# Second graph layer of a GNN: node scores computed turned, from pairs of tiles, and the split of the projection's weights moved behind them

## The chip, the cores and the metric

The kernel runs on one core of one Trainium2 chip. The metric is device time in microseconds from start to end of one execution. All times here are of that core.

## The reference, cut to what matters

The whole program is a graph layer, a feed-forward layer, an attention graph layer and a mixture of experts. The change touches only the start of the attention layer:

```python
def _L1_gnn_ref(h, W, a_l, a_r, src, dst):      # h: 2500 x 1024, already layer-normed
    z = jnp.einsum('ni,hif->nhf', h, W)          # 4 heads of 256
    el = jnp.einsum('nhf,hf->nh', z, a_l)
    er = jnp.einsum('nhf,hf->nh', z, a_r)
    e = jax.nn.leaky_relu(el[src] + er[dst], NEG_SLOPE)
    m = jax.ops.segment_max(e, dst, num_segments=N)
    ...
```

So each node needs eight scores (four `el`, four `er`) and a projected row `z` of 1024. The scores don't need `z`: they are products of `h` with `W` times `a`, which an earlier stage has already made (`g.att`, 1024 x 16: eight columns in a high and a low part).

## The kernel before, in words

2500 nodes are padded to NT = 20 tiles of P = 128 nodes; a row of 1024 is KD = 8 chunks of 128. Float32 accuracy is reached with two fp32r parts of each operand, a high part (`hi`, a rounded copy) and a low part (`lo`, the rest).

`stage_attention` (L1028) begins with a scoring phase. For each of the 20 tiles:

- ScalarE normalises the tile in place (L1185), all twenty tiles of them.
- TensorE turns it with eight 128x128 transposes into PSUM (`turn_tile`, L1100). Two pairs of PSUM banks take turns: even tiles go to `turned`, odd ones to `z`.
- ScalarE copies the turned tile to `hi` (`high`, L1174), and VectorE subtracts to get `lo` (`low`, L1232).
- TensorE multiplies (`score_tile`, L1111): the turned tile, 128x128, is the stationary operand, and the 16 columns of `g.att` stream through. That is 8 chunks x 2 parts = 16 products, each with a new stationary operand. The result is 128 nodes x 16.
- VectorE copies and adds the parts to `g.scores` (L1256, L1257).

TensorE's order is written out: turn tile s+1, then score tile s.

In the same phase the weights of the projection arrive. SyncE loads one 512 KB chunk at a time into `zout` (L1067), two in flight, each waiting until the chunk two before it was split. ScalarE rounds a chunk to `w_hi` (L1179), between its other work for tiles 2 to 9, and GpSimd subtracts to get `w_lo` (L1082).

When all scores are kept, SyncE stores `el` to DRAM (L1069), and GpSimd gathers it by edge with 352 indirect DMAs (L1086), in batches of 32. TensorE turns tile 0 once more and starts on the projection (`z_product`, L1130: 960 products of 128x128 by 128x512). The first Z_FIRST = 160 of them come before the first mask chunk; the others are spread between the 352 mask chunks (L1151, L1153), each of which needs its batch of gathered scores (parts on VectorE L1264 and L1265, turned by TensorE L1141, copied by ScalarE L1206). VectorE takes the largest of each mask chunk (L1271). VectorE's small constants (L1239 to L1248, ending in `pick_ready`, for which ScalarE and TensorE wait before the projection) are made at the start of the stage.

The stage ends with VectorE's L1296, and the next stage (`stage_second_graph`) needs its output.

## Time and profile before

| what | us |
|---|---|
| median of 3 runs | 3203.46 |
| lowest and highest run | 3192.63, 3204.07 |
| the profiled execution, its own time | 3201.89 |
| its span, first to last instruction | 3200.1 |
| TensorE busy | 2847.9 (89%) |
| VectorE busy | 2476.7 (77%) |
| ScalarE busy | 1584.2 (50%) |
| GpSimd busy | 1667.4 (52%) |
| mean granted TensorE clock | 0.937 of full speed |

The span starts with the first instruction. The profiled execution took 1.8 us more than its span, and 1.6 us less than the median. The share of busy time is a mean over all stages: the change lies in one stretch of some 100 us, from 1178 to 1287 us, and is read from the timeline there. A granted clock of 1.00 is TensorE's level of 2.4 GHz and 0.50 the level of 1.2 GHz. "Start" in a timeline row is the start of the first of the instructions that the row merges.

### The profile page before, as it was taken

To read this page: it belongs to the slowest core of one execution; us is meant where nothing else is said; L and a number is where in the kernel's file an instruction comes from. 1 tells how busy PE (TensorE), PEld (TensorE's weight loads), DVE (VectorE), ACT (ScalarE), POOL (GpSimd) and SP (SyncE) were. 2 spreads that over 40 slices of the span, in tenths; PEclk is the share of its full clock that TensorE was granted. 3 is DMA by queue.
4 is the path that set the end of the run, shared out by engine and by line. 5 is a ranking of instruction groups with operands and counts; after the bars stand their busy time and mean duration, and the time that the engine had idled before them with its cause. 6 is when DMAs were issued, how large, how long until landed. Compare 5 with 4: busy or idle time off the path is not lost. (4 is left out here: it accounts for less than half of the span.)

```text
span 3200.1 us, 50381 instructions
## 1 busy us (share of the span) xinstructions
PE 2847.9 (89%) x13830; PEld 2231.5 (70%) x13830; DVE 2476.7 (77%) x5359; ACT 1584.2 (50%) x3067; POOL 1667.4 (52%) x1481
## 2 busy tenths in 40 slices
PE   4999969999987999898989899999999596399997
PEld 3788734444446779776777688888888485388886
DVE  8656679999987663377777899999999785477775
ACT  3565623333334434233333577777777352166564
POOL 1788756666654651677774444444444221043433
PEclk9999989999998985899999899999999798599999
DMA  4333589999980030111111677777778551499997
GB/s 180 114 100 94 174 304 353 349 353 348 351 286 20 37 122 27 29 22 22 22 22 22 204 260 262 260 260 260 261 260 262 183 193 76 171 281 299 285 295 196
DMA packets 193611, 609.63 MB, mean 191 GB/s; under 512 B 41979, under 2 KB 51570, under 8 KB 189758
## 3 DMA queue, kind: packets, MB, share of 16 engines
q0 software_dynamic: 135040, 429.23, 42.3%
q1 hardware_dynamic: 58430, 178.63, 15.8%
q8 instruction: 74, 1.21, 0.2%
q14 instruction: 67, 0.55, 0.1%
HBM read 522.69 MB, written 84.86 MB: 190 GB/s over the span
## 5 line engine op out<-in xcount | busy, mean ns | idle before, releaser
L649 POOL DMA_INDIRECT g_rows<-z_rows,edge_src x704 | 706.8, 1004 | 595.3 <-PE g_totals L1423 305.3
L1086 POOL DMA_INDIRECT shared<-el_rows,edge_src x352 | 335.0, 952 | 172.6 <-issue 107.0
L690 ACT ACTIVATE g_scaled_hi<-g_rows,edge_weight_sorted 128x1024 fp32r<-128x1024 f32 x176 | 202.7, 1152 | 351.9 <-DMA g_rows<-z_rows,edge_src 348.7
L704 PE MATMUL g_sums<-g_rows,g_share 128*128 128x512 f32 x704 | 332.3, 594 | 22.6 <-DMA g_rows<-z_rows,edge_src 22.6
L1416 PE MATMUL g_sums<-g_rows,g_share 128*128 128x256 f32 x1408 | 350.1, 392 | 0.0
L321 POOL DMA_INDIRECT edge_list<-payload,row_i x196 | 261.6, 1335 | 126.3 <-DVE row_i L526 59.0
L1368 ACT ACTIVATE g_scaled_hi<-g_rows,g_factor 128x256 fp32r<-128x256 f32 x704 | 299.9, 496 | 7.5 <-DMA g_rows<-z_rows,edge_src 2.9
L1492 DVE SCALAR_TENSOR_TENSOR g_scaled_lo<-g_rows,g_factor,g_scaled_hi 128x256 fp32r<-128x256 f32 x704 | 293.5, 478 | 1.3 <-ACT g_scaled_hi L1368 1.1
L1416 PEld LDWEIGHTS g_sums<-g_rows,g_share 128*128 128x128 f32 x1408 | 256.4, 192 | 27.9
L1271 DVE TENSOR_REDUCE t_largest<-t_masked 128x4 f32<-128x512 f32 x352 | 231.4, 685 | 52.9 <-PE t_masked L1153 46.7
L725 DVE SCALAR_TENSOR_TENSOR g_scaled_lo<-g_rows,edge_weight_sorted,g_scaled_hi 128x1024 fp32r<-128x1024 f32 x176 | 225.6, 1282 | 43.7 <-ACT g_scaled_hi L690 40.0
L2066 POOL DMA_INDIRECT out_dram<-e_y_out,sorted_token x56 | 111.0, 1982 | 239.9 <-ACT e_y_out L2145 178.0
L704 PEld LDWEIGHTS g_sums<-g_rows,g_share 128*128 128x128 f32 x704 | 133.4, 190 | 123.1 <-issue 107.9
L735 DVE TENSOR_TENSOR x_all<-x_all,g_sums 128x1024 f32 x176 | 213.2, 1212 | 0.4 <-DVE x_all L735 0.4
L1454 DVE TENSOR_TENSOR x_all<-x_all,g_sums 128x1024 f32 x176 | 213.5, 1213 | 0.0
L709 PEld LDWEIGHTS g_sums<-g_scaled_hi,g_goes 128*128 128x128 f32 x352 | 65.8, 187 | 172.9 <-DVE g_scaled_lo L725 165.1
L709 PE MATMUL g_sums<-g_scaled_hi,g_goes 128*128 128x512 f32 x352 | 157.5, 447 | 32.4 <-DVE g_scaled_lo L725 31.1
L1200 ACT ACTIVATE t_apart<-iota,t_minus_place 128x128 fp32r<-128x128 f32 x352 | 125.8, 398 | 108.7 <-PE t_masked L1153 107.9
L1151 PE MATMUL t_masked<-t_never,t_apart 128*128 128x512 f32 x352 | 147.8, 420 | 23.2 <-DVE t_largest L1271 14.5
L1406 PEld LDWEIGHTS g_of_edge<-g_node,g_comes 128*128 128x128 f32 x704 | 93.5, 193 | 73.4 <-ACT g_comes L1350 51.9
L1420 PE MATMUL g_sums<-g_scaled_lo,g_goes 128*128 128x512 f32 x352 | 144.5, 491 | 0.0
L166 PE MATMUL e_hidden<-e_hi,e_w_hi 128*128 128x256 f32 x448 | 128.1, 286 | 18.3 <-DVE e_lo L2169 18.2
(390 smaller groups left out, 7720.0 us busy)
## 6 DMA issues: line engine op xcount, KB each, us to landing
e_raw<-in_L_ffn_rw_dram SPq DMA_DIRECT2D x56, 1024.0 KB, 7.5
g_rows<-z_rows,edge_src POOLq DMA_INDIRECT x704, 5.6
z_rows<-z_zout SPq DMA_DIRECT2D x20, 512.0 KB, 3.2
x_rows<-x_all SPq DMA_DIRECT2D x20, 512.0 KB, 2.6
z_rows<-t_zout SPq DMA_DIRECT2D x20, 512.0 KB, 2.7
s_x<-x_rows SPq DMA_DIRECT2D x20, 512.0 KB, 7.0
xn_rows<-s_rows SPq DMA_DIRECT2D x10, 1024.0 KB, 4.8
z_x<-in_x_dram SPq DMA_DIRECT2D x19, 512.0 KB
```

The costliest lines, as they stand in the source:

```text
L321: pool.indirect_dma_start(out=g.lists[k], out_offset=bass.IndirectOffsetOnAxis(ap=row_i[0:EP, c:c + 1], axis=0), in_=payload[0:EP, c, :], ...
L649: pool.indirect_dma_start(out=r.rows[:, slot, :], out_offset=None, in_=table, in_offset=bass.IndirectOffsetOnAxis(ap=g.src[:, i * GT + q:i ...
L704: nc.tensor.matmul(sums[:, k, h, :], share[:, k, :], r.rows[:, k * GT, h * HALF:(h + 1) * HALF], start=True, stop=False)
L709: mm = nc.tensor.matmul(sums[:, k, h, :], goes[:, k, :], part[:, m, h * HALF:(h + 1) * HALF], start=False, stop=n == 1)
L725: v.scalar_tensor_tensor(out=scaled_lo[:, m, :], in0=r.rows[:, k * GT + 1, :], scalar=g.weight[:, bass.ds(it.i * GT + 1, 1)], in1=scaled_h ...
L735: v.tensor_tensor(to, to, sums[:, it.buf(4)].rearrange("p h n -> p (h n)"), ALU.add).then_inc(added, 1)
L1086: pool.indirect_dma_start(out=g.edge_el[:, n, :], out_offset=None, in_=g.el, in_offset=bass.IndirectOffsetOnAxis(ap=g.src[:, n:n + 1], axi ...
L1271: v.tensor_reduce(largest[:, q, :], masked[:, n % 3, :].rearrange("p (h n) -> p h n", h=HEADS), AX.X, ALU.max).then_inc(taken, 1)
L1368: ins = s.activation(scaled_hi[:, m, cols], r.rows[:, k * GT + 1, cols], ACT.Copy, scale=factor[:, k, 1, h:h + 1])
L1416: t.matmul(sums[:, m, h // 2, h % 2 * HF:(h % 2 + 1) * HF], share[:, m, h, :], r.rows[:, k * GT, h * HF:(h + 1) * HF], start=False, stop=F ...
L1454: v.tensor_tensor(to, to, sums[:, m].rearrange("p h n -> p (h n)"), ALU.add).then_inc(added, 1)
L1492: ins = v.scalar_tensor_tensor(out=scaled_lo[:, m, cols], in0=r.rows[:, k * GT + 1, cols], scalar=factor[:, k, 1, h:h + 1], in1=scaled_hi[ ...
```

## The change

- Scores are computed turned. Tiles are taken in pairs (GT = 2, ten pairs). `hi` and `lo` of a pair go into `pair_hi` and `pair_lo`, of 256 nodes each. The stationary operand is now the 16 columns of `g.att`, and 256 nodes stream through: 16 products for a pair, with a 16 x 256 result. VectorE copies it out (`keep_scores`), and TensorE turns it back with two small transposes (`turn_scores`), all into one bank. After the last pair VectorE copies and adds everything in two instructions.
- Even tiles are now normalised by VectorE, odd ones by ScalarE.
- The weights are loaded by eight loads without waits, to the place where `w_lo` will be. `pair_hi` and `pair_lo` lie where `w_hi` will be. So the split comes behind the last score: ScalarE rounds in four instructions of two chunks, VectorE subtracts in eight, in place. GpSimd does nothing in it.
- VectorE's small constants, and with them `pick_ready`, come behind the split.

```diff
-        w_hi, w_lo = sb("w_hi", [P, KD, D], F32R), sb("w_lo", [P, KD, D], F32R)
+        high_at = nc.sbuf_base
+        w_hi = sb("w_hi", [P, KD, D], F32R)
+        low_at = nc.sbuf_base
+        w_lo = sb("w_lo", [P, KD, D], F32R)
+        w_raw = nc.alloc_sbuf_tensor_at("t_w_raw", [P, KD, D], F32, offset=low_at)
+        pair_bytes = 2 * 4 * KD * GT * P
+        pair_hi = nc.alloc_sbuf_tensor_at("t_pair_hi", [P, 2, KD, GT * P], F32R, offset=high_at)
+        pair_lo = nc.alloc_sbuf_tensor_at("t_pair_lo", [P, 2, KD, GT * P], F32R, offset=high_at + pair_bytes)
...
+        PAIRS, SC = NT // GT, 4 * HEADS
+        score_rows = zout[0:SC, :, 0:GT * P]
...
         def _(sp):
             for c in range(KD):
-                at_least(sp, w_low, c - 1)
-                sp.dma_start(zout[:, c % 2, :].rearrange("p (h f) -> p h f", h=HEADS), w_rows[c]).then_inc(w_in[c % 2], 16)
-            sp.wait_ge(scores_kept, NT)
+                sp.dma_start(w_raw[:, c, :].rearrange("p (h f) -> p h f", h=HEADS), w_rows[c]).then_inc(w_in[c // 2], 16)
+            sp.wait_ge(scores_done, 1)
...
         def _(pool):
-            for c in range(KD):
-                pool.wait_ge(w_in[c % 2], 16 * (c // 2 + 1))
-                pool.wait_ge(w_high, c + 1)
-                q.tensor_tensor(w_lo[:, c, :], zout[:, c % 2, :], w_hi[:, c, :].bitcast(F32),
-                                ALU.subtract).then_inc(w_low, 1)
...
             def turn_tile(n, count):
-                pe.wait_ge(xn_ready, NT if count >= NT else n + 1)
+                if count < NT:
+                    pe.wait_ge((xn_even, xn_odd)[n % 2], n // 2 + 1)
...
+            def score_pair(i):
+                k = i % 2
+                pe.wait_ge(hi_ready, GT * (i + 1))
+                pe.wait_ge(lo_ready, GT * (i + 1))
+                at_least(pe, scores_kept, i - 1)
                 for c in range(KD):
-                    for m, part in enumerate((hi, lo)):
-                        mm = t.matmul(masked[:, k, 0:4 * HEADS], part[:, k, c, :], g.att[:, c, :],
+                    for m, part in enumerate((pair_hi, pair_lo)):
+                        mm = t.matmul(masked[0:SC, k, 0:GT * P], g.att[:, c, :], part[:, k, c, :],
                                       start=c == 0 and m == 0, stop=c == KD - 1 and m == 1)
                 mm.then_inc(scores_ready, 1)
+            def turn_scores(i):
+                pe.wait_ge(scores_kept, i + 1)
+                for q in range(GT):
+                    n = GT * i + q
+                    tr = t.transpose(row_bank[:, n * SC:(n + 1) * SC], score_rows[:, i % 2, q * P:(q + 1) * P],
+                                     g.ident[0:SC, 0:SC])
+                tr.then_inc(turned_back, 1)
+
+            for i in range(PAIRS + 2):
+                if i < PAIRS:
+                    turn_tile(GT * i, GT * i)
+                    turn_tile(GT * i + 1, GT * i + 1)
+                if 1 <= i <= PAIRS:
+                    score_pair(i - 1)
+                if i >= 2:
+                    turn_scores(i - 2)
...
+                if n == 0 and h == 0 and part == 0:
+                    pe.wait_ge(w_high, c // 2 + 1)
+                    pe.wait_ge(w_low, c + 1)
...
-            pe.wait_ge(w_low, KD)
+            turn_tile(0, NT)
+            pe.wait_ge(scores_done, 1)
             pe.wait_ge(pick_ready, 1)
-            turn_tile(0, NT)
...
+            normed(1)
+            for i in range(PAIRS):
+                high(GT * i, GT * i)
+                if i + 1 < PAIRS:
+                    normed(GT * (i + 1) + 1)
+                high(GT * i + 1, GT * i + 1)
+            act.wait_ge(scores_ready, PAIRS)
+            for k in range(KD // 2):
+                act.wait_ge(w_in[k], 32)
+                s.copy(w_hi[:, 2 * k:2 * k + 2, :], w_raw[:, 2 * k:2 * k + 2, :]).then_inc(w_high, 1)
...
+            def normed(n):
+                v.tensor_scalar(g.x_all[:, n, :], g.x_all[:, n, :], rstd[:, n:n + 1], nmr[:, n:n + 1], ALU.mult,
+                                ALU.add).then_inc(xn_even, 1)
+            def keep_scores(i):
+                dve.wait_ge(scores_ready, i + 1)
+                at_least(dve, turned_back, i - 1)
+                v.tensor_copy(score_rows[:, i % 2, :], masked[0:SC, i % 2, 0:GT * P]).then_inc(scores_kept, 1)
+            dve.wait_ge(rstd_ready, 1)
+            normed(0)
+            for i in range(PAIRS):
+                low(GT * i, GT * i)
+                if i + 1 < PAIRS:
+                    normed(GT * (i + 1))
+                low(GT * i + 1, GT * i + 1)
+                if i:
+                    keep_scores(i - 1)
+            keep_scores(PAIRS - 1)
+            dve.wait_ge(turned_back, PAIRS)
+            back = row_bank[:, 0:NT * SC].rearrange("p (t s) -> p t s", t=NT)
+            st.link(v.tensor_copy(g.scores[:], back[:, :, 0:2 * HEADS]))
+            v.tensor_tensor(g.scores[:], g.scores[:], back[:, :, 2 * HEADS:SC], ALU.add).then_inc(scores_done, 1)
+            for c in range(KD):
+                dve.wait_ge(w_high, c // 2 + 1)
+                dve.wait_ge(w_in[c // 2], 32)
+                v.tensor_tensor(w_lo[:, c, :], w_raw[:, c, :], w_hi[:, c, :].bitcast(F32), ALU.subtract).then_inc(w_low, 1)
             v.tensor_scalar(minus_place[:], g.place[:], -1.0, None, ALU.mult)
```

## Rows read from the trace of the kernel before

**Rows 1.** Busy by stretch: us, PE, PEld, DVE, ACT, POOL, PEclk, DMA, GB/s

```profile
1225.00:1280.00 55.00, 55.00 (x265) 55.00 (x263) 17.09 (x33) 21.38 (x20) 0.00 (x0) 0.50 0.00 1
```

**Rows 2.** Timeline of one tile in the scoring phase (start, duration, engine, line)

```profile
1188.08 1.97 PE L1100 MATMUL t_turned<-ident,x_all 128*128 128x128 f32 x8
...
1189.70 0.36 PE L1111 MATMUL t_masked<-att_parts,t_hi 128*128 128x16 f32 x1
...
1193.11 1.97 PE L1100 MATMUL t_z<-ident,x_all 128*128 128x128 f32 x8
```

**Rows 3.** Timeline from the last score to the projection and the gather

```profile
1282.28 0.17 DVE L1256 COPY shared<-t_masked 128x8 f32<-128x8 f32 x1 [3.05 <-PE t_masked L1111]
...
1284.14 1.01 ACT L1174 CAST t_hi<-t_turned 128x1024 fp32r<-128x1024 f32 x1 [7.48 <-PE t_turned L1100]
...
1285.19 1.22 DVE L1232 TENSOR_TENSOR t_lo<-t_turned,t_hi 128x1024 fp32r<-128x1024 f32 x1 [2.54 <-ACT t_hi L1174]
...
1286.56 0.77 PE L1130 MATMUL t_z<-t_w_hi,t_hi 128*128 128x512 f32 x1 [2.49 <-DVE t_lo L1232]
...
1290.41 0.98 POOL L1086 DMA_INDIRECT shared<-el_rows,edge_src  x1 [65.66 <-DMA el_rows<-shared]
```

**Rows 4.** Timeline of the shared expert's router, 256 rows streamed past 16 columns, full clock

```profile
2542.79 0.28 PE L1657 MATMUL s_logits<-s_hi,s_rw_parts 128*16 128x256 f32 x1
...
2544.64 1.04 PE L1610 MATMUL s_turned<-ident,s_rows 128*128 128x128 f32 x8
...
2545.43 0.48 PE L166 MATMUL s_y<-s_w_hi,s_h_hi 128*128 128x512 f32 x1
```

**Rows 5.** Timeline of the start of the stage

```profile
1178.84 0.34 DVE L1239 TENSOR_SCALAR t_minus_place<-edge_place 128x352 f32<-128x352 f32 x1
1178.96 2.37 ACT L1185 ACTIVATE x_all<-x_all,t_nmr,t_rstd 128x1024 f32<-128x1024 f32 x2 [0.56 <-DVE t_nmr L1237]
...
1180.12 0.49 DVE L1248 TENSOR_SCALAR t_never<-ident 128x128 fp32r<-128x128 f32 x3
```

**Rows 6.** VectorE's 128x1024 tensor-scalar from and to SBUF (ns: min/median/max)

```profile
L563 DVE TENSOR_SCALAR quant<-raw,scale x8: 732/736/971, 153.4 to 268.1; 128x1024 f32<-128x1024 f32 x8
```

**Rows 7.** Timeline: its result copied out and turned back

```profile
2681.21 0.36 ACT L1708 COPY s_kept<-s_logits 16x256 f32<-16x256 f32 x1 [1.01 <-PE s_logits L1658]
...
2681.62 1.40 PE L1631 MATMUL s_turned<-ident,s_kept 16*128 16x16 f32 x20 [0.45 <-ACT s_kept L1708]
```

**Rows 8.** Busy by stretch, where TensorE's clock rises, and where it doesn't

```profile
1038.30:1041.70 3.40, 3.40 (x13) 3.01 (x13) 1.15 (x3) 2.06 (x3) 0.34 (x1) 0.51 0.00 0
1041.70:1045.00 3.30, 3.30 (x18) 2.71 (x18) 1.63 (x2) 1.01 (x2) 2.08 (x1) 0.99 0.00 0
2734.80:2738.20 3.40, 3.40 (x18) 3.40 (x18) 3.40 (x4) 0.00 (x0) 0.00 (x0) 0.50 0.00 0
```

**Rows 9.** Timeline of TensorE in the first stretch of rows 8

```profile
1038.16 1.78 PE L846 MATMUL f_turned<-ident,f_rows 128*128 128x128 f32 x8 [2.08 <-DVE f_lo L978]
1039.59 0.78 PE L859 MATMUL f_h<-f_t,f_hi 128*128 128x512 f32 x1
```

**Rows 10.** Timeline: the first layer's weights, loaded and split in the same way

```profile
2.31 3.02 SPq L263 DMA_DIRECT2D w_raw<-in_L_gnn_W_dram  x4
...
19.12 1.90 ACT L399 CAST w_hi<-w_raw 128x2048 fp32r<-128x2048 f32 x1 [0.62 <-DMA w_raw<-in_L_gnn_W_dram]
...
28.32 4.62 DVE L481 TENSOR_TENSOR w_lo<-w_raw,w_hi 128x1024 fp32r<-128x1024 f32 x4
```

**Rows 11.** Timeline of the first mask chunk

```profile
1332.55 1.06 PE L1141 MATMUL t_row_bank<-ident,t_el_parts 128*64 128x128 f32 x4 [4.62 <-DVE t_el_parts L1265]
...
1334.28 0.79 PE L1151 MATMUL t_masked<-t_never,t_apart 128*128 128x512 f32 x1 [0.67 <-ACT t_el_rows L1206]
```

**Rows 12.** Busy by stretch, just behind the first mask chunk

```profile
1335.00:1345.00 10.00, 9.40 (x38) 7.25 (x36) 5.72 (x11) 3.98 (x10) 7.56 (x9) 0.81 0.06 2
```

**Rows 13.** The page's group of TensorE's products in plain float32, 256 columns

```profile
L1416 PE MATMUL g_sums<-g_rows,g_share 128*128 128x256 f32 x1408 | 350.1, 392 | 0.0
```

More of the change, by code:

```diff
@@ L1045, in stage_attention @@
         masked, row_bank = a.psum("t_masked", [P, 3, HALF]), a.psum("t_row_bank", [P, HALF])
[L1046 removed]
+        PAIRS, SC = NT // GT, 4 * HEADS
+        score_rows = zout[0:SC, :, 0:GT * P]
+        w_in = [sem(f"w_in{k}") for k in range(KD // 2)]
+        xn_even, xn_odd = sem("xn_even"), sem("xn_odd")
         el_in = [sem(f"el_in{b}") for b in range(NB)]
         stored = [sem(f"stored{k}") for k in range(2)]
[L1049 removed]
+        (w_high, w_low, std_ready, rstd_ready, turned_back, scores_done, turned_ready, hi_ready, lo_ready, scores_ready,
          scores_kept, el_stored, apart_ready, pick_ready, parts_ready, rows_turned, rows_ready, masked_ready,
          taken, z_ready, z_kept, v_done) = (sem(n) for n in (
[L1052 removed]
+             "w_high w_low std_ready rstd_ready turned_back scores_done turned_ready hi_ready lo_ready scores_ready "
              "scores_kept el_stored apart_ready pick_ready parts_ready rows_turned rows_ready masked_ready "
@@ L1171, in high @@
                 act.wait_ge(turned_ready, count + 1)
-                at_least(act, scores_ready, min(count - 1, NT))
-                at_least(act, z_ready, 2 * (count - NT - 1))
-                s.copy(hi[:, n % 2].rearrange("p k n -> p (k n)"),
-                       bank_of(count)[:].rearrange("p h n -> p (h n)")).then_inc(hi_ready, 1)
-            def weight(c):
-                act.wait_ge(w_in[c % 2], 16 * (c // 2 + 1))
-                s.copy(w_hi[:, c, :], zout[:, c % 2, :]).then_inc(w_high, 1)
+                if count < NT:
+                    at_least(act, scores_ready, n // GT - 1)
+                    s.copy(pair_hi[:, n // GT % 2, :, n % GT * P:(n % GT + 1) * P],
+                           bank_of(count)[:].rearrange("p h (c n) -> p (h c) n", n=P)).then_inc(hi_ready, 1)
+                else:
+                    at_least(act, z_ready, 2 * (n - 1))
+                    s.copy(hi[:, n % 2].rearrange("p k n -> p (k n)"),
+                           bank_of(count)[:].rearrange("p h n -> p (h n)")).then_inc(hi_ready, 1)
+            def normed(n):
+                s.activation(g.x_all[:, n, :], g.x_all[:, n, :], ACT.Identity, bias=nmr[:, n:n + 1],
+                             scale=rstd[:, n:n + 1]).then_inc(xn_odd, 1)
             s.activation(std[:], g.node_mv[:, :, 1], ACT.Sqrt, bias=g.eps[:, 0:1]).then_inc(std_ready, 1)
             act.wait_ge(rstd_ready, 1)
-            for n in range(NT + 1):
-                if n < NT:
-                    s.activation(g.x_all[:, n, :], g.x_all[:, n, :], ACT.Identity, bias=nmr[:, n:n + 1],
-                                 scale=rstd[:, n:n + 1]).then_inc(xn_ready, 1)
-                if n:
-                    high(n - 1, n - 1)
-                if 2 <= n < 2 + KD:
-                    weight(n - 2)
+            normed(1)
[8 more added lines that the diff above has]
+                s.copy(w_hi[:, 2 * k:2 * k + 2, :], w_raw[:, 2 * k:2 * k + 2, :]).then_inc(w_high, 1)
             def keep(j):
@@ L1249, in _ @@
             ins.then_inc(pick_ready, 1)
-            for n in range(NT + 1):
-                if n < NT:
-                    low(n, n)
-                if n:
-                    m = n - 1
-                    dve.wait_ge(scores_ready, m + 1)
-                    st.link(v.tensor_copy(g.scores[:, m, :], masked[:, m % 2, 0:2 * HEADS]))
-                    v.tensor_tensor(g.scores[:, m, :], g.scores[:, m, :], masked[:, m % 2, 2 * HEADS:4 * HEADS],
-                                    ALU.add).then_inc(scores_kept, 1)
             def parts(b):
```

22 lines of the change are left out of this document (8 added, 14 removed).

## The prediction

> **What bounds the kernel now.** I read the page's shares first: TensorE is busy 89% of the span at a mean clock of 0.937, so most stages are TensorE's and hold the full clock. The table of 40 slices has its long stretch of half clock in slices 15 and 16. A table by stretch shows what lies there [rows 1]: from 1225 to 1280 us TensorE is busy without a gap, at PEclk 0.50, while VectorE and ScalarE have a third or less. It is the scoring phase, and TensorE at half clock is its bound.
>
> One tile there [rows 2]: its eight transposes take 1.62 us to the first product, the sixteen products 3.41 us to the next tile's transposes. So a tile costs 5.03 us and a product 0.213 us, although only 16 columns stream: the new 128x128 stationary operand of each product is what takes the time. Twenty tiles are 100.6 us.
>
> After the last score [rows 3] VectorE copies at 1282.28 (I call this moment T), `high` starts at 1284.14, `low` at 1285.19, the projection at 1286.56. From these rows one `high` gives to the next step 1.05 us after its start, one `low` 1.37 us after it; and the projection starts at T + 4.28, the gather at T + 8.13.
>
> **The change, part by part.**
>
> *Products.* A pair now takes 16 products where two tiles took 32, and the router does just such ones: 16 products of 256 rows past 16 or 8 columns in 1.85 us, 0.116 each, at the full clock, with 0.79 us for the eight transposes behind them [rows 4]. At half clock I take twice the product's 256-column time, 0.213 us: the same as an old product, so 3.41 us for a pair where there were 6.82. With two sets of transposes (2 x 1.62) and the two small ones back, a pair costs TensorE 6.9 us at half clock, and 2 x 0.79 + 1.87 + 0.26 = 3.7 us at the full one. It was 10.06.
>
> *Other engines in a pair.* Normalising was 20 times ScalarE, two of them in 2.37 us [rows 5], 1.13 to 1.24 each; now ten are VectorE's, a tensor-scalar from SBUF to SBUF with 0.74 us, up to 0.97 when slow [rows 6]. ScalarE has 2 x 0.91 + 1.13 = 2.95 us in a pair. VectorE has two `low` of 1.15, one normalising and one copy of 16 x 256. The nearest row to that copy is ScalarE's with 0.36 us; turning back costs 1.40 / 20 = 0.07 us per transpose plus some 0.1 us of start, so I take 0.13 each [rows 7]. VectorE: 2 x 1.15 + 0.64 + 0.30 = 3.24 us. The tiny copies and adds at L1256 and L1257 go, and cost nothing now: TensorE covers them. At half clock TensorE is thus the bound, 6.9 us per pair. At the full clock no engine fills the pair; a loop through all of them does, over two pairs: `low` of an odd tile 1.34, second turn of a pair 0.82, products 1.87, turning back 0.26, the next turn 1.07, `high` 0.91, normalising 1.13, `high` 1.05, and so to `low` again: 8.45 us, or 4.23 per pair. (0.82 is 0.79 with a semaphore, 1.07 is 1.04 with one.) With VectorE at 0.97 for the normalising it is 4.3.
>
> *Which clock?* Before, the clock stayed at 0.50 with TensorE fully occupied. In the first feed-forward stage it rose at 1041.7 after 1.4 us of transposes and 2.1 us of long products at half clock [rows 8, 9]. From 2734.8 to 2738.2 products whose time went to their stationary operand left it at 0.50 although TensorE was busy throughout [rows 8]. The new pair, at half clock, is 3.2 us of transposes and 3.4 us of products that stream for all their time, with no gap: much nearer to the first case. I take it that the clock rises behind the first pair, and stays. The Trainium skill speaks against it: "TensorE: Matmul & The Clock Gate", Part 4 (PE-mode transpose), says that the full clock does not engage for transposes. Half of TensorE's time in the new pair is transposes, so by that rule the phase would stay at half clock and the total be the first rival's, 3175 us. Rows 9 do not contradict the rule, as products followed there.
>
> *The phase.* It starts at 1178.96 [rows 5]. The first pair: normalising 0.80, turning 2.04 (1.97 and a semaphore [rows 2]), `high` 1.05, `low` 1.15, VectorE's next normalising 0.80, then two turns 3.24 and the products 3.77 with their result: 12.8 us. Nine pairs at 4.23 follow, less 1.9 for the last, before whose products nothing is turned (2 x 0.82 + 0.26): 36.2. The last score is ready at 1178.96 + 49.0 = 1228.0, call it T'. At half clock it is 8 x 6.9 + 3.4 = 58.6 instead of 36.2, T' = 1250.4. T was 1282.28: the phase gives 54.3 us, or 31.9 at half clock.
>
> *The weights.* Before, split and loads lay beside the scores and cost nothing; that cover is gone. The loads themselves stay hidden: in the first stage four loads of 1 MB, issued from 2.31 us, had all landed when the last cast began at 19.12 [rows 10], and here 4 MB have 49 us. The split: the first cast of two chunks 1.95 us, then VectorE's eight subtractions, 2 x 4.62 = 9.24 us (four in 4.62), which hide ScalarE's other three casts (1.90 each, 5.7 us) [rows 10]. Then VectorE's constants up to `pick_ready`, 1.77 us (1178.84 to 1180.61) [rows 5], for which ScalarE's `high` of tile 0 and TensorE wait: they were free before, and are now on the path. With 1.05 for `high` and 1.37 for `low` the projection starts at T' + 15.4, where it was T + 4.28: 11.1 us lost. The sixteen waits added in the first projection half are passed already; between nothing and 1 us, I take 0. GpSimd's eight subtractions go and gain nothing, as it only waited for the stored scores.
>
> *The gather.* It started at T + 8.13, behind two VectorE instructions of some 0.36 us and the store. Now 0.42 us for the last pair's copy, 0.4 for turning back and 0.7 for a copy and an addition over 20 tiles stand ahead of the store, estimated from rows 7 and from the small instructions of rows 5: T' + 9.3, 1.2 us more. What of the 11.1 us reaches the end? Before, TensorE had done its 160 early products 4.62 us ahead of the first batch of scores, at 1327.93, and the first mask chunk came at 1334.28, T + 52.0 [rows 11]. Now the batch is there at T' + 9.3 + 42.1 = T' + 51.4, and TensorE is through its 160 products at T' + 15.4 + 41.4 = T' + 56.8: it no longer waits. The first chunk comes at T' + 58.5, so 6.5 us are lost, and 4.6 us were covered by the old wait. Behind that wait the clock was 0.81 over ten microseconds [rows 12], 1.9 us of products at half clock, which I take as saved (between 0 and 1.9). From there on TensorE sets the pace as before, with the gather further ahead, so the shift is carried to the end of the stage, and by the stages behind it to the end.
>
> *Sum*: -54.3 + 6.5 - 1.9 = -49.7 us, against the profiled execution's own 3201.89, which is 1.6 us under the median: 3152 us.
>
> **The rivals.**
>
> 1. *The clock stays at half in the scoring phase.* For it: it was so before, the other row of rows 8, and the rule above. Against it: rows 9, and that new products stream for all their time. -31.9 + 4.6 = -27.3: 3175 us.
> 2. *The clock rises late, or falls back between pairs*, as TensorE would idle 0.5 us of each 4.23 at the full clock. Each pair at half clock costs 2.6 us: 3155 to 3172 us.
> 3. *Slower: the new products are no fp32r ones in their cost.* Plain float32 products of 256 columns took 350.1 / 1408 = 0.249 us apart [rows 13], 2.1 times the router's 0.116. At half clock that is 0.45 us, a pair 3.2 + 7.2 + 0.3 = 10.8 us, the phase some 110 us against 103.3, and with 4.6 to 6.5 us behind it 3213 to 3215 us. The sign turns at 0.37 us per product. Against it: operands and router row are fp32r.
> 4. *The gather sets the pace of the attention loop throughout.* Then only its 1.2 us are lost behind the scores, and the end is 3149 us. For it: TensorE waited for the first batch [rows 11]. Against it: the gather starts 1.2 us later than before, the projection 11.1 us, so its lead only grows.
>
> **How the numbers follow.** Forecast 0.58, with 3144 to 3160 for its unknown costs (cycle 4.0 to 4.8 per pair, a clock that rises up to two pairs later, the 1.9 us); rival 1 0.28, 3167 to 3181; rival 2 0.07; rival 4 0.04; rival 3 0.03. The range is 3144 to 3178: 3178 takes in most of rival 1. What a measurement of this kernel can tell from no change is about 0.5%, 16 us. All cases but rival 3 are faster by more; rival 3 lies within 16 us of no change at its price and over it if the products cost a little more: 0.97 faster, 0.02 the same, 0.01 slower.
>
> **What the changed profile would show.** Right: products of 256 rows at L1111's successor 0.21 us apart at first, then 0.12; PEclk at 1.0 from the second or third pair; ten pairs in some 49 us; ScalarE's four casts and VectorE's eight subtractions behind them; the projection some 15.4 us behind the last score; no wait before the first mask chunk; the stage's end at some 1725 us instead of 1775. Wrong: PEclk 0.50 through the phase (rival 1), products 0.25 us apart or more (rival 3), loads that land behind the last score, or a gather wait that comes back in the loop.

## The result, and the profile after

| | before | after |
|---|---|---|
| median | 3201.56 us (8 runs, 3187.98 to 3204.07) | 3151.97 us (7 runs, 3145.80 to 3157.79) |
| profiled execution | 3201.89 us | 3150.44 us |
| its span | 3200.1 us | 3148.5 us |
| mean granted clock of TensorE | 0.937 | 0.953 |

The ratio of the times is 0.9856, with an interval of 0.9838 to 0.9873: 1.4% faster, 49.6 us in the medians.

The first thing to look at is whether the long stretch of half clock is gone. The page's 40 slices (tenths of full speed) of the profile after:

```profile
PEclk9999989999998998999999999999999797699998
```

Slices 15 and 16 held 8 and 5 before and hold 9 and 8 now. The start of the stage shows how. Its timeline (start, duration, engine, line):

```profile
1177.42 0.18 DVE L1268 SCALAR_TENSOR_TENSOR t_nmr<-node_mv,t_rstd 128x20 f32<-128x20 f32 x1
...
1178.51 1.97 PE L1105 MATMUL t_turned<-ident,x_all 128*128 128x128 f32 x8 [6.81 <-DVE x_all L1272]
...
1180.27 1.91 PE L1105 MATMUL t_z<-ident,x_all 128*128 128x128 f32 x8
...
1183.56 1.10 PE L1105 MATMUL t_turned<-ident,x_all 128*128 128x128 f32 x8 [1.38 <-DVE x_all L1272]
...
1185.79 0.36 PE L1116 MATMUL t_masked<-t_pair_hi,att_parts 128*16 128x256 f32 x1
```

The first tile's transposes take 1.97 us, those of the third 1.10 us: the clock doubled between them, before the first product ran. The table by stretch confirms it (us, then busy time of PE, PEld, DVE, ACT, POOL, each with its instructions, PEclk, DMA, GB/s):

```profile
1178.50:1182.80 4.30, 3.67 (x16) 3.27 (x16) 1.24 (x2) 2.67 (x4) 0.00 (x0) 0.50 1.00 346
1182.90:1225.00 42.10, 39.48 (x322) 31.91 (x322) 32.42 (x37) 27.15 (x27) 0.00 (x0) 1.00 0.20 62
```

Sixteen transposes and then no work of TensorE lie in the first stretch; through all ten pairs' products behind it the clock is 1.00, where [rows 1] had 0.50. The DMA columns show the weights: they come in at 346 GB/s in the first stretch and are long there when the split begins.

Behind the last score:

```profile
1225.00 7.30 ACT L1215 CAST t_w_hi<-t_w_raw 128x2048 fp32r<-128x2048 f32 x4 [3.51 <-PE t_masked L1116]
1225.00 0.41 DVE L1278 COPY t_zout<-t_masked 16x256 f32<-16x256 f32 x1 [1.86 <-PE t_masked L1116]
...
1226.93 9.17 DVE L1297 TENSOR_TENSOR t_w_lo<-t_w_raw,t_w_hi 128x1024 fp32r<-128x1024 f32 x8 [0.45 <-ACT t_w_hi L1215]
...
1232.84 1.85 POOL L1090 DMA_INDIRECT shared<-el_rows,edge_src  x1 [72.34 <-DMA el_rows<-shared]
1235.00 2.03 POOL L1090 DMA_INDIRECT shared<-el_rows,edge_src  x1 [0.31 <-issue]
...
1237.90 1.01 ACT L1197 CAST t_hi<-t_turned 128x1024 fp32r<-128x1024 f32 x1 [5.60 <-DVE t_never L1307]
1238.94 1.22 DVE L1263 TENSOR_TENSOR t_lo<-t_turned,t_hi 128x1024 fp32r<-128x1024 f32 x1 [1.08 <-ACT t_hi L1197]
1240.53 0.77 PE L1149 MATMUL t_z<-t_w_hi,t_hi 128*128 128x512 f32 x1 [13.74 <-DVE t_lo L1263]
...
1281.39 0.60 PE L1160 MATMUL t_row_bank<-ident,t_el_parts 128*64 128x128 f32 x4
1282.66 0.50 PE L1170 MATMUL t_masked<-t_never,t_apart 128*128 128x512 f32 x1 [0.67 <-ACT t_el_rows L1231]
```

This answers to [rows 3, 11]. The bracket at 1240.53 is the price of the moved split: TensorE idle for 13.74 us. At 1281.39 there is no bracket: the wait of 4.62 us of [rows 11] is gone. The time goes as follows; zero is the moment at which the scalars of the normalising are ready (the end of the row at 1177.42 is read as 1177.62; before it was 1178.95), T the moment of the last copy of scores.

| stretch | before | after | difference | forecast |
|---|---|---|---|---|
| scalars to last score (T) | 103.3 | 47.4 | -56.0 | -54.3 |
| T to projection | 4.28 | 15.53 | +11.3 | +11.1 |
| T to first gather | 8.13 | 7.84 | -0.3 | +1.2 |
| T to first mask chunk | 52.0 | 57.7 | +5.7 | +6.5 |
| first mask chunk to end of the stage | 440.6 | 435.5 | -5.2 | -1.9 |
| the stage | 596.0 | 540.5 | -55.5 | -49.7 |
| behind the stage | 1425.2 | 1430.4 | +5.2 | 0 |

Ahead of zero the execution after was 1.3 us earlier, which makes the 51.6 us between the spans. The total is near the forecast although the stage gained 5.8 us more than forecast. Behind the stage all kernels here run the same instructions, and in fourteen profiled executions they took 1423.3 to 1432.9 us: such a difference belongs to the execution, not to the change.

### The profile page after: what moved, and what is told of

The parts are those of the page before. It is cut to its first block and busy times, and to the rows that moved or that the text cites. A ratio compares the mean times of both kernels' runs of the same rounds, so it can differ in the third digit from the quotient of the medians.

```text
span 3148.5 us, 50069 instructions
## 1 busy us (share of the span) xinstructions
PE 2782.8 (88%) x13690; PEld 2161.4 (69%) x13690; DVE 2489.3 (79%) x5349; ACT 1571.5 (50%) x3053; POOL 1638.2 (52%) x1473
## 5 line engine op out<-in xcount | busy, mean ns | idle before, releaser
L649 POOL DMA_INDIRECT g_rows<-z_rows,edge_src x704 | 690.9, 981 | 612.0 <-PE g_totals L1473 315.3
L1551 DVE TENSOR_TENSOR e_w_lo<-e_raw,e_w_hi 128x2048 fp32r<-128x2048 f32 x56 | 127.8, 2284 | 29.4 <-ACT e_w_hi L2189 20.4
L1456 PEld LDWEIGHTS g_of_edge<-g_node,g_comes 128*128 128x128 f32 x704 | 93.5, 193 | 73.4 <-ACT g_comes L1400 51.9
```

The lines of the kernel that those rows point to most:

```text
L649: pool.indirect_dma_start(out=r.rows[:, slot, :], out_offset=None, in_=table, in_offset=bass.IndirectOffsetOnAxis(ap=g.src[:, i * GT + q:i ...
```

## The experiments

In the texts on record A is the forecast's theory, or what the result left of it, and B its rival for that run; each says what it means. All times in the table count from the ready scalars, as above; "last product" is the start of the last product of the scores. "Half clock" is the time, between first mask chunk and end of the stage, that the trace's clock record has at half.

| kernel | time | last product | projection | first gather | first mask chunk | end | half clock |
|---|---|---|---|---|---|---|---|
| before | 3201.89 | 102.9 | 107.6 | 111.5 | 155.3 | 596.0 | 35 |
| after | 3150.44 | 47.1 | 62.9 | 55.2 | 105.0 | 540.5 | 24 |
| after_again | 3149.78 | 47.9 | 63.8 | 56.6 | 105.6 | 544.0 | 31 |
| e1_old_products | 3203.63 | 103.6 | 119.7 | 110.8 | 161.7 | 597.0 | 24 |
| e2_one_product | 3148.24 | 46.5 | 62.6 | 55.6 | 105.0 | 541.4 | 27 |
| e3_double_products | 3169.58 | 62.5 | 78.3 | 70.8 | 121.2 | 557.7 | 27 |
| e5_scalar_norms | 3152.06 | 47.4 | 63.3 | 56.0 | 105.3 | 540.9 | 24 |
| e4_constants_first | 3144.91 | 48.4 | 61.3 | 56.9 | 103.4 | 539.5 | 20 |
| e8_tile_first | 3147.17 | 47.1 | 52.9 | 55.8 | 102.0 | 544.1 | 40 |
| e7_gather_8_later | 3162.29 | 47.1 | 63.5 | 66.1 | 109.9 | 550.8 | 35 |
| e9_tile_first_184 | 3153.31 | 47.1 | 52.9 | 56.1 | 103.4 | 544.4 | 44 |
| e10_before_184 | 3202.89 | 100.1 | 104.8 | 107.6 | 153.6 | 590.5 | 39 |
| e11_constants_184 | 3151.13 | 48.6 | 61.5 | 57.5 | 110.8 | 542.9 | 27 |
| e12_norm_ahead | 3143.22 | 42.7 | 58.8 | 52.1 | 101.4 | 537.5 | 27 |

The times are the profiled executions'. Behind the stage lie up to 10 us that no edit touches, so single times are not compared closer than that; the stage is. But the two profiles of the kernel after (after and after_again) differ too, by 0.8 us at the last product and 3.5 us at the end of the stage: a smaller difference between two kernels shows nothing by itself.

### The products' orientation alone undone: e1_old_products

```diff
-                for c in range(KD):
-                    for m, part in enumerate((pair_hi, pair_lo)):
-                        mm = t.matmul(masked[0:SC, k, 0:GT * P], g.att[:, c, :], part[:, k, c, :],
+                for q in range(GT):
+                    for c in range(KD):
+                        for m, part in enumerate((pair_hi, pair_lo)):
+                            mm = t.matmul(masked[:, k, q * SC:(q + 1) * SC], part[:, k, c, q * P:(q + 1) * P], g.att[:, c, :],
```

> The changed kernel with its pairs, buffers and weights, but the products in the old form: the turned tile is the stationary operand and 16 columns stream, 32 products for a pair, and nothing is turned back. Theory A (streaming rows is what lets the clock rise, and the clock is most of the gain): TensorE falls to or stays at half clock, a pair takes about 10 us, the last score comes about 100 us after the stage's scalars are ready (47 in the changed kernel, 103 in the one before), and the time is about 3205 us. Rival B (the clock rises because tiles are turned in pairs or for another reason, not because of the products' form): PEclk 1.0, an old product 0.11 us, a pair 5.1 to 5.5 us, last score at 55 us, time about 3160 us.

The whole gain is gone: 3203.63 us, with 3208.71 for the kernel before beside it, last product at 103.6. So everything else of the change (pairs, VectorE's half of the normalising, the weights in place) gives the scoring phase nothing as long as the products are the old ones. The clock is the interesting part, in its table by stretch:

```profile
1184.00:1186.90 2.90, 1.13 (x9) 0.86 (x8) 2.81 (x3) 1.87 (x2) 0.00 (x0) 1.00 1.09 352
1187.00:1283.00 96.00, 95.73 (x453) 95.76 (x453) 31.04 (x45) 26.56 (x26) 0.00 (x0) 0.50 0.07 22
```

Here too the clock rose behind the sixteen transposes. It fell again, at 1186.95, before the first product at 1188.86, and under the old products it stayed at 0.50 for 96 us with TensorE occupied for 95.73 of them. In e4 (below) the clock also rose and fell ahead of the first products, and under the new ones it came back:

```profile
1183.80:1187.00 3.20, 1.42 (x13) 1.10 (x11) 2.84 (x3) 2.27 (x3) 0.00 (x0) 1.00 1.10 350
1187.20:1190.40 3.20, 2.92 (x14) 2.55 (x15) 2.08 (x3) 3.10 (x3) 0.00 (x0) 0.50 1.10 348
1190.60:1228.00 37.40, 35.70 (x294) 29.07 (x293) 28.73 (x33) 23.42 (x23) 0.00 (x0) 1.00 0.07 22
```

The same phase of e1 shows what the weights' move costs by itself. Its first mask chunk comes 6.3 us later than that of before (161.7 against 155.3), its loop takes 5.3 us less (435.3 against 440.6), and the stage ends only 1.1 us later, less than two profiles of one kernel differ by.

### How much of a pair is products: e2_one_product, e3_double_products

```diff
-                for c in range(KD):
-                    for m, part in enumerate((pair_hi, pair_lo)):
-                        mm = t.matmul(masked[0:SC, k, 0:GT * P], g.att[:, c, :], part[:, k, c, :],
+                mm = t.matmul(masked[0:SC, k, 0:GT * P], g.att[:, 0, :], pair_hi[:, k, 0, :], start=True, stop=True)
```

> The changed kernel with one of the 16 products of each pair; the other 15 are left out, so the scores lack them. TensorE does almost only transposes in the phase. By the rule that the full clock does not engage for transposes: PEclk 0.50, a pair costs TensorE 3.5 us and the loop through the engines about 5.5 us, last score at 55 us or more. If transposes count as well as products, as the rise ahead of the first product in the changed kernel suggests: PEclk 1.0 and a pair of about 3.2 to 3.6 us, bound by VectorE, last score at 35 to 38 us.

```diff
+                for r in range(2):
+                    for c in range(KD):
+                        for m, part in enumerate((pair_hi, pair_lo)):
```

> The changed kernel with every product of the scores done twice into the same sum (the scores come out doubled). My theory (a loop through all engines, with the products on it, sets 4.23 us per pair): each pair grows by the 16 products, 1.87 us, to 6.1 us; last score at 47 + 18.7 = 66 us, time +18.7. Rival (VectorE or ScalarE sets the pair and products lie beside them): a pair grows by 0.5 us at most, the last score comes at 52 us or earlier.

The first leaves out fifteen of the sixteen products of each pair, the second runs all of them twice. Leaving them out moved the last product by 0.6 us, from 47.1 to 46.5: nowhere near the 35 to 38 us that were expected. A part of that is the clock, which in e2 rose later (at 1189.03) and fell to 0.50 twice, from 1209.5 to 1216.3 and from 1223.2 on; the rest shows where the clock is full. The timeline of e2, PE's first turn of each pair and VectorE's work ahead of it:

```profile
1193.36 1.22 DVE L1257 TENSOR_TENSOR t_pair_lo<-t_turned,t_pair_hi 128x1024 fp32r<-128x1024 f32 x1 [0.59 <-ACT t_pair_hi L1190]
...
1194.50 0.80 DVE L1269 TENSOR_SCALAR x_all<-x_all,t_rstd,t_nmr 128x1024 f32<-128x1024 f32 x1
...
1195.36 1.09 PE L1105 MATMUL t_turned<-ident,x_all 128*128 128x128 f32 x8 [1.37 <-DVE x_all L1269]
...
1196.49 1.02 ACT L1190 CAST t_pair_hi<-t_turned 128x1024 fp32r<-128x1024 f32 x1 [1.12 <-PE t_turned L1105]
...
1197.54 1.22 DVE L1257 TENSOR_TENSOR t_pair_lo<-t_turned,t_pair_hi 128x1024 fp32r<-128x1024 f32 x1 [0.59 <-ACT t_pair_hi L1190]
...
1198.68 0.80 DVE L1269 TENSOR_SCALAR x_all<-x_all,t_rstd,t_nmr 128x1024 f32<-128x1024 f32 x1
...
1199.54 1.09 PE L1105 MATMUL t_turned<-ident,x_all 128*128 128x128 f32 x8 [1.37 <-DVE x_all L1269]
```

A loop of 4.18 us without any product in it: turn of the even tile, 1.13 us to its `high`, 1.05 to its `low`, 1.14 to VectorE's normalising of the next even tile, 0.86 to that tile's turn. The bracket names it: TensorE waits for `x_all` of VectorE. This loop exists in the kernel after as well, and the forecast had not seen it.

Doubling moved the last product by 15.4 us, 1.54 per pair for 1.87 of added products. In e3 TensorE has no gap left:

```profile
1191.00:1245.00 54.00, 54.00 (x464) 44.95 (x462) 31.37 (x35) 25.29 (x25) 0.00 (x0) 1.00 0.10 31
```

Its pair takes 5.86 us (first turns at 1206.49 and 1212.35). Less the added 1.87, TensorE alone needs 3.99 us for a pair of the kernel after, not the 3.7 that I had added up: the two turns take 1.72 us to the first product instead of 1.58, and the products 2.05 to the small transposes back instead of 1.87. The last product was expected at 66 us and came at 62.5. The forecast's loop holds the products of one pair in two, so doubling them lengthens it by only 0.94 us per pair; what sets e3's pair is TensorE's own work.

Which bound sets the pair of the kernel after? Its timeline, from one second turn of a pair to the one two pairs later, has every step of the forecast's loop:

```profile
1197.83 1.06 PE L1105 MATMUL t_z<-ident,x_all 128*128 128x128 f32 x8 [0.31 <-DVE t_pair_lo L1260]
1198.65 0.36 PE L1116 MATMUL t_masked<-t_pair_hi,att_parts 128*16 128x256 f32 x1
...
1200.70 0.29 PE L1124 MATMUL t_row_bank<-ident,t_zout 16*128 16x16 f32 x2
1200.92 1.09 PE L1105 MATMUL t_turned<-ident,x_all 128*128 128x128 f32 x8
...
1202.05 1.01 ACT L1193 CAST t_pair_hi<-t_turned 128x1024 fp32r<-128x1024 f32 x1 [1.44 <-PE t_turned L1105]
1202.96 1.25 ACT L1201 ACTIVATE x_all<-x_all,t_nmr,t_rstd 128x1024 f32<-128x1024 f32 x1
1204.11 1.00 ACT L1193 CAST t_pair_hi<-t_z 128x1024 fp32r<-128x1024 f32 x1
...
1205.14 1.22 DVE L1260 TENSOR_TENSOR t_pair_lo<-t_z,t_pair_hi 128x1024 fp32r<-128x1024 f32 x1
...
1206.51 1.07 PE L1105 MATMUL t_z<-ident,x_all 128*128 128x128 f32 x8 [0.31 <-DVE t_pair_lo L1260]
```

From step to step: second turn 0.82, products 2.05, turning back 0.22, next turn 1.13, `high` 0.91, ScalarE's normalising 1.15, `high` 1.03, `low` 1.37, and TensorE waits for this last one. That is 8.68 us for two pairs, 4.34 each, and the pairs take 4.18 and 4.50 us in turn, 8.68 together. So the forecast's loop does set the pace, 0.23 us longer than the 8.45 on record; the loop of 4.18 is 4% shorter and takes over in e2, where the products are gone from the long one; TensorE's 3.99 is 8% shorter. Cheaper products would bring 0.16 us a pair at most, until the loop of 4.18 holds.

### Whose normalising: e5_scalar_norms

```diff
             act.wait_ge(rstd_ready, 1)
+            normed(0)
             normed(1)
...
                 if i + 1 < PAIRS:
-                    normed(GT * (i + 1) + 1)
+                    normed(GT * (i + 1))
                 high(GT * i + 1, GT * i + 1)
+                if i + 1 < PAIRS:
+                    normed(GT * (i + 1) + 1)
```

> The changed kernel with all twenty tiles normalised on ScalarE, as before. The loop through the engines: ScalarE has 2 x 0.91 + 2 x 1.13 = 4.1 us in a pair, under the 4.3 that a pair takes. If the loop's order decides, a pair takes 4.3 to 4.8 us and the time grows by 0 to 5 us; if the split of the normalising is what the change lives on, a pair takes over 5.3 us and the time grows by more than 10 us.

ScalarE normalises all tiles, as before. The last product starts at 47.4 instead of 47.1 and the stage ends 0.4 us later, both less than the two profiles of the kernel after differ by; two of its pairs take 8.68 us as well (4.24 and 4.44 by the starts of their products). Moving half of the normalising to VectorE was worth nothing that can be told from zero.

### That loop taken away: e12_norm_ahead

```diff
             normed(0)
+            normed(2)
             for i in range(PAIRS):
                 low(GT * i, GT * i)
-                if i + 1 < PAIRS:
-                    normed(GT * (i + 1))
                 low(GT * i + 1, GT * i + 1)
+                if i + 2 < PAIRS:
+                    normed(GT * (i + 2))
```

> One product per pair, as in the run with one product (15 of 16 left out), and VectorE normalises an even tile a pair earlier, behind both subtractions instead of between them. There a pair took 4.18 us without its products. Theory (a loop that I had left out: turn of the even tile 1.13, its high part 1.05, its low part 1.14, VectorE's normalising of the next even tile 0.86, and the turn again): that loop is cut, and while the clock is full a pair takes 3.4 to 3.8 us. Rival (VectorE's or ScalarE's own work fills 4.18 us): the pair stays at 4.1 to 4.2 us.

Fifteen of sixteen products are left out here as in e2, so of the work only VectorE's order differs. The first turns of its pairs, in the timeline of TensorE:

```profile
1192.07 1.06 PE L1105 MATMUL t_turned<-ident,x_all 128*128 128x128 f32 x8 [0.77 <-DVE t_pair_lo L1257]
...
1195.60 1.06 PE L1105 MATMUL t_turned<-ident,x_all 128*128 128x128 f32 x8 [0.77 <-DVE t_pair_lo L1257]
...
1199.80 1.06 PE L1105 MATMUL t_turned<-ident,x_all 128*128 128x128 f32 x8 [0.77 <-DVE t_pair_lo L1257]
```

They stand 3.53 and 4.20 us apart in turn, 3.86 on average, and wait for `low` instead of the normalising. The last product came 3.7 us earlier than in e2 (42.7 against 46.5), some of it by the clock, which was at 0.50 for 3.4 us here from 1207.6 on and for 10.7 us in e2. So the loop over VectorE's normalising did bound e2; the next bound stands at 3.9, just over the 3.4 to 3.8 expected, and what it is was not followed. With all sixteen products, where the forecast's loop of 4.34 and TensorE's own 3.99 remain, this order was not tried.

### The front of the projection: e4_constants_first, e8_tile_first, after_again

```diff
             dve.wait_ge(rstd_ready, 1)
             normed(0)
+            v.tensor_scalar(minus_place[:], g.place[:], -1.0, None, ALU.mult)
...
+            ins.then_inc(pick_ready, 1)
```

> VectorE's constants up to pick_ready moved from behind the split into VectorE's wait for the first turned tile (3.1 us idle there). They are 1.8 us on the path: the projection starts 1.8 us sooner behind the last score, at 14.0 instead of 15.85 us behind the start of the last product, and the time falls by 1.8 us, since the gather's first batch is there 5 us before TensorE wants it. Rival: the constants delay the first pair, or the gather is the bound already: no change.

e8 does this, and also turns tile 0 ahead of the last turning back and makes its `high` and `low` ahead of the split:

```diff
+                if i == PAIRS + 1:
+                    turn_tile(0, NT)
...
+            act.wait_ge(pick_ready, 1)
+            high(0, NT)
             act.wait_ge(scores_ready, PAIRS)
...
+            low(0, NT)
             for c in range(KD):
```

> As the constants first, and tile 0 of the projection is turned right behind the last products, with its high and low parts ahead of the split, so that TensorE starts with the first split chunk instead of the last. My theory (the split is on the path, but the first 5 us of any gain are all that the gather leaves): the projection starts about 5 us behind the last score, its first half is paced by VectorE's subtractions, TensorE reaches the first mask chunk about 7 us before the others and now waits for the gather; the time falls by 5 to 7 us against the changed kernel. Rival (the gather has more slack than I think): it falls by 9 to 11 us.

> The changed kernel itself, on the same chip as the three runs beside it: 3152 us, and the length of the stage 540 us with some us to and fro, as the spells of half clock at the batches' borders fall.

Over five rounds on one chip, against the kernel before:

| kernel | median | ratio to before, interval |
|---|---|---|
| after_again | 3150.97 us | 0.9851 (0.9826 to 0.9876) |
| e4_constants_first | 3146.60 us | 0.9835 (0.9811 to 0.9859) |
| e8_tile_first | 3148.93 us | 0.9845 (0.9820 to 0.9869) |

e4 brought the projection from 15.85 to 12.95 us behind the last product, the 1.77 us of constants and 1.1 more. Its phase was 1.3 us longer, as the clock fell for 3.4 us, and its stage ended at 539.5, 1.0 and 4.5 us ahead of the two profiles of the kernel after. Its median is the lowest of the kernels that compute everything, but the intervals overlap: likely better, not shown.

e8 brought the projection forward by 10 us, and the stage did not end earlier; the 5 to 7 us expected did not come. What stands in its way is the old wait, back at the first mask chunk (timeline of TensorE):

```profile
1277.66 1.06 PE L1162 MATMUL t_row_bank<-ident,t_el_parts 128*64 128x128 f32 x4 [4.90 <-DVE t_el_parts L1317]
...
1279.38 0.79 PE L1172 MATMUL t_masked<-t_never,t_apart 128*128 128x512 f32 x1 [0.67 <-ACT t_el_rows L1234]
```

TensorE idles for 4.90 us, as it did for 4.62 before, and the first mask chunk comes only 3.1 us earlier than after. Durations of 1.06 and 0.79 instead of 0.60 and 0.50 show the half clock behind the wait. The loop then takes 442.1 us, with 40 us of half clock, against 435.5 with 24 and 438.5 with 31 in the two profiles of the kernel after.

### The gather: e7_gather_8_later

```diff
-            st.link(v.tensor_copy(g.scores[:], back[:, :, 0:2 * HEADS]))
-            v.tensor_tensor(g.scores[:], g.scores[:], back[:, :, 2 * HEADS:SC], ALU.add).then_inc(scores_done, 1)
             for c in range(KD):
...
+                if c == 7:
+                    st.link(v.tensor_copy(g.scores[:], back[:, :, 0:2 * HEADS]))
+                    v.tensor_tensor(g.scores[:], g.scores[:], back[:, :, 2 * HEADS:SC], ALU.add).then_inc(scores_done, 1)
```

> The changed kernel with the addition that completes the scores, and so the gather, behind all eight subtractions of the split: the gather starts 9 us later. Theory (the gather's first batch is ready 5 us before TensorE wants it): 5 us of these are free, the first mask chunk comes some 4 us later, and the stage grows by 3 to 6 us. If the gather has no slack, it grows by 9 us; if it has 9 us or more, by nothing.

The gather starts 10.8 us later and the stage ends 10.3 us later than in the first profile of the kernel after, 6.8 later than in the second. I had expected 3 to 6, from some 5 us of slack at the first batch. The first mask chunk did lose only 4.9 us, with this wait:

```profile
1284.85 1.06 PE L1160 MATMUL t_row_bank<-ident,t_el_parts 128*64 128x128 f32 x4 [3.92 <-DVE t_el_parts L1316]
...
1286.58 0.79 PE L1170 MATMUL t_masked<-t_never,t_apart 128*128 128x512 f32 x1 [0.67 <-ACT t_el_rows L1231]
```

The other 5.4 us are the loop's: 440.9 us with 35 us of half clock, where the kernel after has 435.5 with 24, or 438.5 with 31 in its second profile. So between 2 and 5 us of it, as 4.5 us of half clock lie right behind this wait and none behind the first mask chunk of either profile of the kernel after.

Is the gather then the bound of the whole loop? Its 352 calls of 1.26 us (0.95 and 0.30 between them) make 442 us, as long as the loop itself. I compared, for each batch of 32, the start of its last gather with VectorE's use of the batch. Where VectorE waits, as for the first batch of e8, that is 2.8 us. In the kernel after it is 5.6 to 8.1 us for batches 2 to 11, in e7 4.1 to 9.5. So batches have been ready for some 3 us or more when they are used, and from the second batch on the gather is not what the loop waits for; but it is never far. In e4 it is 3.0 to 4.5 us: there the gather is practically the bound, and VectorE waited 0.51 and 1.47 us for two of the batches.

The first mask chunk is not the only place where TensorE waits for `t_el_parts`. In every kernel here it does so at each later batch too, for 1.3 to 4.2 us, although most of the batches have landed by then. "No wait" in this document means none ahead of the first mask chunk.

### More products ahead of the first mask chunk: e9, e10, e11

All three have

```diff
-Z_FIRST = 160
+Z_FIRST = 184
```

e9 with the edits of e8, e10 with the kernel before, e11 with those of e4.

> Tile 0 first, with 184 instead of 160 projection products ahead of the first mask chunk, which is what fits into TensorE's 4.9 us wait for the gather there. Theory (the early start was given back in that wait and in more half clock behind it): TensorE no longer idles ahead of the first mask chunk, the 24 products (5.5 us) leave the loop, which then runs at the gather's pace of 40.2 us per batch; the stage shrinks from 544 to 536 to 539 us, and the time falls to 3142 to 3145 us. Rival (the gather sets the end all the same and the half-clock spells stay): 3148 us, as with 160.

> The kernel before with 184 early products: no part of the change. Its 4.6 us wait of TensorE for the first batch is filled. If that wait and the half clock behind it cost the time that the change gets back in the loop, the part of the stage behind the last score shrinks from 493 us by 4 to 7 us. If they cost nothing (the gather's pace sets the end), by less than 2 us.

> The constants first, with 184 early products. There the gather's first batch was ready 2 to 3 us before TensorE wanted it, and parts were made within 2 us of each later batch. Theory (the gather is the next bound): the first mask chunk comes 5.5 us later, the loop catches up to the gather's pace and no further: stage within 3 us of 539.5. Rival (TensorE's work alone sets the end): the same 539.5, too, but with parts 4 us and more behind the gather at every batch.

e9 filled its wait, as the idle time of 4.90 us became 0.5, but its stage ended at 544.4, where e8's did and not at 536 to 539. The wait came back one batch later: TensorE idled for 3.60 us at the second batch, where e8 has 1.89, and VectorE had waited 1.99 us for the gather there. Its half clock did not shrink either, 44 us against 40. Its median is 3150.79 us over five rounds, 0.9841 of before (0.9828 to 0.9855): no gain over 160. e11's stage ended 3.4 us later than e4's, as its first mask chunk came 7.3 us later; its batches lay ready for 7 us and more at every use, so the gather was not its bound. In e10 the wait of the kernel before was filled too, and from the last product to the end it took 490.4 us against 493.0. That is less than the 4 to 7 us expected, and 2.6 us between two single profiles is within their spread; the half clock was 39 us against 35. So filling the wait with products did not bring the time back, neither in e9 nor clearly in e10. e10's phase shows the old products against the clock once more:

```profile
1184.00:1189.00 5.00, 3.67 (x16) 3.27 (x16) 2.30 (x11) 4.08 (x4) 0.00 (x0) 0.50 0.65 210
1189.50:1192.70 3.20, 2.98 (x28) 3.02 (x28) 1.62 (x4) 3.01 (x4) 1.26 (x1) 1.00 0.02 5
1192.90:1284.00 91.10, 91.10 (x436) 91.10 (x435) 28.01 (x54) 42.77 (x41) 17.40 (x8) 0.50 0.12 35
```

Here TensorE was occupied for 2.98 of 3.20 us at the full clock, twenty of its instructions being products of 16 columns, and yet the clock fell and did not come back.

## Why the prediction came out as it did

- **The mechanism** was right: fewer products that stream 256 columns, and the full clock with them. e1 gives the whole gain back by the products alone. How the 56 us divide between fewer products and the clock was not measured: no run held the new products at half clock throughout. Rival 3 (dear products) is out: at the full clock products stand 0.115 us apart (1185.99, 1186.11, 1186.22), and in e4 at half clock 0.21 (1189.64, 1189.86, 1190.07), the forecast's 0.213.
- **When the clock rises** was placed wrongly. I had it rise behind the first pair's products; it rose at 1182.85, behind transposes alone, and in the second profile 3.5 us later against zero, still 0.28 us ahead of the first product. The first pair began its products 8.2 us behind zero instead of 9.0, and they and their result took 2.1 us instead of 3.8: 2.5 us of the phase. Rival 1 and the rule behind it are out for this phase. Rival 2 shows nowhere in the kernel after; in e4 the clock fell once for 3.4 us, at a price of 1.3 us.
- **Which loop sets the pair** was right, and its size nearly: 8.68 us for two pairs where the step had 8.45, most of it because the products took 2.05 us instead of 1.87. Eight pairs took 4.18 or 4.50 us each, five of the one and three of the other, 4.30 on average, where I had 4.23: 0.6 us more in all, within the cycle's range. What was missed is how near the next bounds lie: a second loop of 4.18 us per pair, over VectorE's normalising between its two subtractions, was left out (e2, e12), and TensorE's own 3.99 was put at 3.7 (e3). VectorE's part of a pair was summed with 0.64 us for the normalising although its row says 0.74; it took 0.91 to the next step.
- **The last pair** was 2.72 us behind its predecessor instead of 2.33. Together: 47.4 us of phase against 49.0.
- **The weights** cost 15.5 us from last score to projection against 15.4, term by term: first cast 1.93, eight subtractions 9.17, constants 1.8. The loads were hidden.
- **The gather's start** was mis-sized: T + 7.8 instead of T + 9.3. It changed nothing: VectorE took up the first batch 98 us behind zero, and TensorE came to it at 103.8. It started early although its first two calls were slow (below), as those come behind the start.
- **The first mask chunk** came at T + 57.7 against 58.5, with no wait ahead of it, as the step said.
- **The clock term of the loop** was mis-sized in the first profile, -5.2 against -1.9, and right in the second one, -2.1. In ten of the eleven profiles with 160 early products (before, after twice, e1, e2, e3, e5, e7, e8, e12) the loop's length less half of its time at half clock is 422.2 to 423.6 us. The eleventh, e4, has 425.8: at the two batches for which VectorE waited, TensorE idled 1.9 us more than in the kernel after. So but for e4 a loop of the same work differs by its spells of half clock and little else. In the second profile these are 30.6 us, in before 35.0, and the 4.4 us between them are the spell behind the old wait: 2.2 us, the term that the forecast took as 1.9. The first profile had 7 us fewer besides, at the same work: luck.
- **"The shift is carried to the end as before"** held for what moved here. It is no rule: in e7 and e8 a shift of the gather or of the projection came out otherwise than its slack said, as a wait at the first mask chunk costs its own length and then 4.4 to 5.6 us of half clock right behind it (before, e7, e8).
- **Rival 4**, the gather as the pace of the loop, is out for this kernel by the 3 us or so for which batches lie ready, but e4 reaches it at two batches.
- **The sum** was 3152 (3201.89 - 49.7 = 3152.2), the median 3151.97. That is closer than the steps, and luck: the stage gained 5.8 us more in the profiled execution, and 5.2 us were lost behind it, where nothing had changed. In the second profile the stage gained 51.9 us and the rest lost 0.3.

## What to carry to other kernels

A product with few columns costs its stationary operand: put the narrow matrix there and stream the long one, and look at the granted clock as well, to which the forecast's sum owed 22 of the phase's 54 us. Before costing a pipeline by its slowest engine, write down each loop of dependencies, those too that an engine's own order makes between two unrelated pieces of work; when several come within a few per cent, making one stage cheaper brings next to nothing. A gain ahead of a join of two paths is worth only what the other path has as slack, and a wait that comes back costs the clock behind it too. Filling the wait with other work can move it to the next join, as in e9.

## What the runs showed of the hardware

- *Transposes alone brought the full clock.* In the kernel after it rose from 0.50 to 1.00 behind 16 transposes of 128x128 float32 (3.67 us busy in 4.30), with no product among them; in after_again it also rose before the first product, at 1187.00 against 1187.28. In e2, with one product to 16 transposes, it was 1.00 over 20 us with TensorE busy for 11.48 of them:

```profile
1189.20:1209.20 20.00, 11.48 (x88) 8.88 (x86) 17.15 (x20) 14.38 (x15) 0.00 (x0) 1.00 0.22 70
```

  It did not stay there: in e2 the clock was at 0.50 from 1209.5 to 1216.3 and again from 1223.2 to the end of the phase, and in e12, with the same products, from 1207.6 to 1211.0. What made it fall is not shown.

  The Trainium skill, "TensorE: Matmul & The Clock Gate", Part 4 (PE-mode transpose), says that the full clock does not engage for transposes; this trace disagrees as to the rise, and the measurement decides.

- *An occupied TensorE is not enough for the clock.* Products that change a 128x128 stationary operand for 16 columns held it at 0.50 with 95.73 of 96.00 us busy (e1) and 91.10 of 91.10 (e10), also where it had just been at 1.00.
- *The first two gathers were twice as long.* They took 1.85 and 2.03 us beside VectorE's subtractions from two operands in SBUF, 0.95 each once these had ended; before, without the split beside them, they took 0.98 and 0.97. In e7 the gather starts behind the split, and they took 0.98 each; in e2 the first one, beside it, took 3.44. The third starts at 1237.34, when VectorE makes its constants from one operand, with 0.95. The Trainium skill, "GPSIMD Engine Reference", section 1 (Specifications), says that GpSimd shares its interface to SBUF with VectorE and that VectorE's instructions with two SBUF inputs contend for it; the rows agree.
